# Attention scores from 32-row stripes of TensorE's array, one PSUM bank each, with 616-column softmax operations

**Profile.** The page is one execution under the profiler, slowest core; times in us unless marked ns, Lnnn a source line. Parts: engine busy times, 40 slices in busy tenths (PEclk is TensorE's granted clock), DMA queues, the critical chain, the costliest instruction groups (busy, mean ns, idle before and its releaser), DMA issues.

```text
span 93.0 us, 1359 instructions; the slowest of 8 cores (88.6 to 93.0 us)
## 1 busy us (share of the span) xinstructions
PE 76.7 (82%) x437; PEld 51.6 (55%) x438; DVE 63.7 (68%) x193; ACT 50.0 (54%) x116; POOL 20.7 (22%) x28
## 2 busy tenths in 40 slices
PE   5958944999899708994898987999799999699940
PEld 2247823698699505550664656987469464264410
DVE  1447941659879932899998999439843918889870
ACT  6032059658887577496585756865629851201100
POOL 0022000000042309079044000263113603800000
PEclk9999996558999996699999999999999659999999
DMA  2999505998999300000000000000000000000101
GB/s 56 207 261 270 176 7 196 379 382 276 314 278 247 148 0 0 0 0 0 0 7 0 0 0 0 0 0 0 0 7 0 0 0 0 4 0 0 56 0 56
DMA packets 2616, 7.74 MB, mean 83 GB/s; under 512 B 682, under 2 KB 1330, under 8 KB 1970
## 3 DMA queue, kind: packets, MB, share of 16 engines
q1 hardware_dynamic: 2610, 7.66, 27.0%
HBM read 7.40 MB, written 0.26 MB: 82 GB/s over the span
## 4 chain that ended last, share of the span: by engine, by line
PE 28%; DVE 24%; DMA 20%; SPq 14%; ACT 7%; issue 4%; DVEq 0%
DMA ew<-experts 20%; PE bank L503 8%; PE bank L413 5%; DVE e_acc L1012 4%; PE bank L426 3%; DVE a1t_row_max L823 3%; DVE a0t_probs L828 3%; SPq L319 3%; DVE f_hmax L923 3%; PE bank L445 3%; PE bank L398 2%; PE bank L361 2%; DVE f_hm L947 2%; ACT a0t_probs L615 2%; SPq L321 1%
## 5 line engine op out<-in xcount | busy, mean ns | idle before, releaser
L510 PE MATMUL bank<-warm 128*64 128x512 bf16 x40 | 11.8, 434 | 0.9 <-DVE minus_half L1021 0.9
L1162 POOL TENSOR_TENSOR ew_low<-ew,ew_high 128x512 f16<-128x512 f32 x8 | 9.3, 1168 | 5.8 <-ACT ew_high L600 5.8
L413 PEld LDWEIGHTS bank<-v_blocks,a0t_probsT 128*128 128x128 f32 x80 | 9.5, 192 | 0.2
L413 PE MATMUL bank<-v_blocks,a0t_probsT 128*128 128x51 f32 x80 | 9.4, 271 | 0.0
L386 PE MATMUL bank<-k_blocks,a0t_qT 128*128 128x308 f32 x16 | 6.5, 549 | 2.8 <-ACT a0t_qT L600 2.8
L510 PEld LDWEIGHTS bank<-warm 128*64 128x64 bf16 x40 | 4.3, 121 | 5.9 <-issue 2.8
L398 PE MATMUL bank<-first,a0t_probs 128*128 128x128 f32 x40 | 6.6, 314 | 1.0 <-ACT a0t_probs L615 1.0
L1012 DVE SCALAR_TENSOR_TENSOR e_acc<-bank,e_mix_w,e_acc 128x256 f32<-128x256 f32 x14 | 6.7, 481 | 1.2
L635 ACT ACTIVATE w_r<-w 128x512 f32<-128x512 f32 x8 | 4.9, 618 | 3.9 <-DMA w<-w 3.9
L398 PEld LDWEIGHTS bank<-first,a0t_probs 128*128 128x128 f32 x40 | 5.3, 164 | 1.9 <-issue 1.9
L600 ACT ACTIVATE ew<-ew 128x512 f32<-128x512 f32 x8 | 5.0, 623 | 2.3 <-DMA ew<-experts 2.3
(11 more groups left out here) (164 smaller groups left out, 160.3 us busy)
## 6 DMA issues: line engine op xcount, KB each, us to landing
w<-w SPq DMA_DIRECT2D x2, 1024.0 KB, 12.2
ew<-experts SPq DMA_DIRECT2D x2, 1024.0 KB, 18.0
layer_sb<-layer SPq DMA_DIRECT2D x1, 1024.0 KB, 17.4
b_sb<-b SPq DMA_DIRECT2D x1, 512.0 KB
first<-pack_a SPq DMA_DIRECT2D x1, 424.0 KB, 4.0
x_in<-x SPq DMA_DIRECT2D x2, 128.0 KB, 3.4
wq_sb<-wq SPq DMA_DIRECT2D x1, 256.0 KB, 4.8
wv_sb<-wv SPq DMA_DIRECT2D x1, 256.0 KB, 5.8
```

Source lines behind the costliest of these rows:

```text
L413: mm = pe.matmul(a.bank(3)[:, h * VW:(h + VH) * VW], a.probsT[:, c, :], v_blocks[a.layer][:, c, :, :].rearrange("p h w -> p (h w)"), start ...
L510: pe.matmul(bank[0:64, :], warm[:, :], warm[:, :].unsqueeze(1).to_broadcast([P, HALF // 64, 64]), start=True, stop=True)
L1162: G.tensor_tensor(ew_low[:, c, 2 * g:2 * g + 2, :].rearrange("p e n -> p (e n)"), ew[:, c, 2 * g:2 * g + 2, :].rearrange("p e n -> p (e n) ...
```

**Starting point.**

- time, median of 3 runs (lowest, highest): 93.51 us (92.45, 94.91)
- span of the profiled execution, slowest core (core 6): 93.0 us
- spans of the eight cores: 88.6 to 93.0 us
- TensorE matmul, VectorE, ScalarE, GpSimd busy: 82%, 68%, 54%, 22%
- score matmuls (L386), layer 0 and layer 1: 6.5 us and 5.0 us, 16 records each
- the chain that ended last, by engine: PE 28%, DVE 24%, DMA 20%, SPq 14%, ACT 7%

**Computes.**

```python
    def _L0_xattn_ref(query_states, key_states, value_states, Wq, Wk, Wv, Wo):
        ...
        scores = jnp.einsum('bhqd,bhkd->bhqk', q, k) * SCALE
        attn = jax.nn.softmax(scores, axis=-1)
        out = jnp.einsum('bhqk,bhkd->bhqd', attn, v)
...
    x = x + jnp.tanh(g_xattn[0]) * _L0_xattn_ref(_layernorm(x, axis=-1), ctx_1024, ctx_1024, L0_xattn_Wq, L0_xattn_Wk, L0_xattn_Wv, L0_xattn_Wo)
    x = x + jnp.tanh(g_ffn[0]) * _L0_ffn_ref(_layernorm(x, axis=-1), L0_ffn_w1, L0_ffn_b1, L0_ffn_w2, L0_ffn_b2)
    x = x + jnp.tanh(g_xattn[1]) * _L1_xattn_ref(_layernorm(x, axis=-1), ctx_1024, L1_xattn_W_q, L1_xattn_W_kv, L1_xattn_W_proj)
    x = x + jnp.tanh(g_ffn[1]) * _L1_ffn_ref(_layernorm(x, axis=-1), L1_ffn_router_w, L1_ffn_router_b, L1_ffn_expert_w, L1_ffn_expert_b)
```

**Patch.** The array is used as four stripes of 32 rows. A stripe holds the queries of two heads, and its matmul takes only those 32 rows and 2 x 77 = 154 columns of keys; four such matmuls, one per stripe, write four different banks, and eight of them (two halves of the heads, each with four stripes) make the scores of a tile. The columns moved in one matmul go from 308 to 154, and the number of score matmuls per tile from 4 to 8. The keys are kept as 154 instead of 616 columns per half; their mask is made on the chip by two small sums. The four banks of a tile are now one tensor, and a maximum, a subtraction and an exponential each cover 616 columns (154 of each bank), so there are two of each per tile instead of four. The first maximum waits for all eight score matmuls, and the first transpose of the probabilities waits until both subtractions are done. The steps' places in the lists of TensorE, ScalarE and VectorE change with it. Two semaphores of the experts become one.

```diff
@@ -24,9 +24,11 @@
 FC = F // P
 E = 8
 HALF = 512
-GROUPS = 4
-GH = H // GROUPS
-GK = GH * KEYS
+STRIPES = 4
+STRIPE = P // STRIPES
+SH = STRIPE // HD
+SK = SH * KEYS
+OK = STRIPES * SK
 HK = H * KEYS
 PC = -(-HK // P)
 VH = 3
...
@@ -207,8 +208,8 @@
             return ctx.enter_context(nc.semaphore(n))
 
 
-        banks = [[ctx.enter_context(nc.psum_tensor(f"bank{t}{i}", [P, HALF], F32)) for i in range(4)]
-                 for t in range(T)]
+        psum = [ctx.enter_context(nc.psum_tensor(f"bank{t}", [P, STRIPES, HALF], F32)) for t in range(T)]
+        banks = [[psum[t][:, i, :] for i in range(STRIPES)] for t in range(T)]
 
 
         x_in = [sb(f"x_in{t}", [P, D]) for t in range(T)]
...
@@ -244,7 +245,8 @@
         minus_magic = sb("minus_magic", [P, 1])
         seen = sb("seen", [P, 1])
         table = sb("table", [P, 3])
-        k_blocks = [sb(f"k_blocks{n}", [P, C, 8, KEYS]) for n in range(2)]
+        pair_mask = sb("pair_mask", [P, 2, SH])
+        k_blocks = [sb(f"k_blocks{n}", [P, C, SH, KEYS]) for n in range(2)]
         v_blocks = [sb(f"v_blocks{n}", [P, PC, VH, VW]) for n in range(2)]
         abs_sum = sb("abs_sum", [P, 2, 4])
         w_sum, w_mean, w_inv, w_deq = (sb(n, [P, 2]) for n in ("w_sum", "w_mean", "w_inv", "w_deq"))
...
@@ -257,6 +259,7 @@
 
 
         A0 = [Attention(sb, sem, 0, t, banks[t], x_in[t]) for t in range(T)]
+        all_scores = [psum[t][:, :, 0:C * SK].rearrange("p g (o n) -> p g o n", o=C) for t in range(T)]
         FF = [FeedForward(sb, sem, t, banks[t]) for t in range(T)]
         A1 = [Attention(sb, sem, 1, t, banks[t], FF[t].x_out, A0[t]) for t in range(T)]
         EX = [Experts(sb, sem, t, banks[t], banks[0][2 + t]) for t in range(T)]
...
@@ -374,18 +378,20 @@
                                        a.xT[:, k, :], start=(k == 0), stop=(k == C - 1))
                 mm.then_inc(a.s_q_psum, 1)
 
-            def scores(a, groups=range(GROUPS)):
+            def scores(a):
+
                 pe.wait_ge(a.s_qT, a.nth(1))
-                for g in groups:
-                    o = g // 2
-                    pe.wait_ge(s_k[a.layer], o + 1)
-                    if a.layer == 0 and a.t == 1 and a.score_bank[g] == 2:
-                        pe.wait_ge(s_v[0], 1)
-                    if a.layer == 1 and a.t == 0 and a.score_bank[g] == 3:
-                        pe.wait_ge(s_v1_copy, 1)
-                    pe.matmul(a.bank(g)[:, 0:GK], a.qT[:, o, :],
-                              k_blocks[a.layer][:, o, GH * (g % 2):GH * (g % 2 + 1), :].rearrange("p h k -> p (h k)"),
-                              start=True, stop=True).then_inc(a.s_scores, 1)
+                pe.wait_ge(s_k[a.layer], C)
+                if a.layer == 0 and a.t == 1:
+                    pe.wait_ge(s_v[0], 1)
+                if a.layer == 1 and a.t == 0:
+                    pe.wait_ge(s_v1_copy, 1)
+                for o in range(C):
+                    for g in range(STRIPES):
+                        rows = slice(g * STRIPE, (g + 1) * STRIPE)
+                        pe.matmul(all_scores[a.t][:, g, o, :], a.qT[rows, o, :],
+                                  k_blocks[a.layer][rows, o, :, :].rearrange("p h k -> p (h k)"),
+                                  start=True, stop=True, tile_position=(g * STRIPE, 0)).then_inc(a.s_scores, 1)
 
             def probs_turn(a):
...
@@ -393,7 +399,8 @@
                     chunks = range(4 * b, min(4 * b + 4, PC))
                     last_row = min(P * (chunks[-1] + 1), HK) - 1
                     pe.wait_ge(s_fixed, 6)
-                    pe.wait_ge(a.s_probs, a.nth(last_row // GK + 1, 4))
+                    pe.wait_ge(a.s_shifted, a.nth(C, C))
+                    pe.wait_ge(a.s_probs, a.nth(last_row // OK + 1, C))
                     for n, c in enumerate(chunks):
                         mm = pe.transpose(a.bank(b)[:, n * P:(n + 1) * P], a.probs[:, c * P:(c + 1) * P], ident)
                     mm.then_inc(a.s_probsT_psum, 1)
...
@@ -522,11 +529,10 @@
             query(A0[1])
             pe.wait_ge(s_wv0, 16)
             values(0, banks[1][3])
-            scores(A0[1], (0, 1))
             value_rows(0, banks[1][2])
             probs_turn(A0[0])
+            scores(A0[1])
             weight_sum(0, A0[0].bank(3)[:, H * VW:H * VW + PIECES])
-            scores(A0[1], (2, 3))
             pe.wait_ge(s_mean[0], 1)
             weigh(A0[0])
             keep_warm(2, banks[0][3])
...
@@ -557,18 +563,16 @@
             keep_warm(2, banks[1][3])
             query(A1[0])
             keep_warm(1, banks[1][3])
-            scores(A1[0], (0, 1))
             hidden_turn(FF[1])
-            scores(A1[0], (2, 3))
+            scores(A1[0])
             ff_out(FF[1])
             probs_turn(A1[0])
             query_turn(A1[1])
             weigh(A1[0], range(4))
             query(A1[1])
             weigh(A1[0], range(4, PC))
-            scores(A1[1], (0, 1))
+            scores(A1[1])
             heads_turn(A1[0])
-            scores(A1[1], (2, 3))
             attn_out(A1[0])
             keep_warm(3, banks[0][0])
             probs_turn(A1[1])
...
@@ -611,8 +615,8 @@
 
                 if g == 0:
                     act.wait_ge(a.s_rstd, a.nth(1))
-                act.wait_ge(a.s_shifted, a.nth(g + 1, 4))
-                nc.scalar.activation(a.probs[:, g * GK:(g + 1) * GK], a.probs[:, g * GK:(g + 1) * GK], ACT.Exp,
+                act.wait_ge(a.s_shifted, a.nth(g + 1, C))
+                nc.scalar.activation(a.probs[:, g * OK:(g + 1) * OK], a.probs[:, g * OK:(g + 1) * OK], ACT.Exp,
                                      scale=a.rstd[:, 0:1]).then_inc(a.s_probs, 1)
 
             def probs_turned(a, b):
...
@@ -702,27 +706,23 @@
                 copy(pick[:, n * KEYS:(n + 1) * KEYS], ident[0:KEYS, 0:KEYS]).then_inc(s_pick, 1)
             query(A0[0])
             turned(A0[1])
+            query(A0[1])
+            soft(A0[0], 0)
+            value_high(0, banks[1][3])
+            soft(A0[0], 1)
             weight_abs(0, 0)
             weight_abs(0, 1)
-            soft(A0[0], 0)
-            soft(A0[0], 1)
-            query(A0[1])
-            soft(A0[0], 2)
-            value_high(0, banks[1][3])
-            soft(A0[0], 3)
             weight_abs(0, 2)
             weight_abs(0, 3)
             act.wait_ge(s_gates_in, 32)
             nc.scalar.activation(gates[:, :], gates[:, :], ACT.Tanh).then_inc(s_gate, 1)
-            soft(A0[1], 0)
             probs_turned(A0[0], 0)
             probs_turned(A0[0], 2)
+            soft(A0[1], 0)
             weight_abs(1, 0)
+            weight_abs(1, 1)
             soft(A0[1], 1)
-            weight_abs(1, 1)
             weight_abs(1, 2)
-            soft(A0[1], 2)
-            soft(A0[1], 3)
             weight_abs(1, 3)
             heads_turned(A0[0])
             ternary(0, 0)
...
@@ -755,10 +755,9 @@
             turned(A1[0])
             query(A1[0])
             nc.scalar.activation(table[:, 2:3], ones[:, 0:1], ACT.Exp)
-            soft(A1[0], 0)
             hidden_turned(FF[1])
-            for g in range(1, GROUPS):
-                soft(A1[0], g)
+            for o in range(C):
+                soft(A1[0], o)
             probs_turned(A1[0], 0)
             probs_turned(A1[0], 2)
             turned(A1[1])
...
@@ -766,8 +765,8 @@
             query(A1[1])
             expert_high(3)
             heads_turned(A1[0])
-            for g in range(GROUPS):
-                soft(A1[1], g)
+            for o in range(C):
+                soft(A1[1], o)
             probs_turned(A1[1], 0)
             probs_turned(A1[1], 2)
             expert_turned(EX[0])
...
@@ -799,8 +798,8 @@
 
                 for o in range(C):
                     dve.wait_ge(s_k_psum[0], o + 1)
-                    V.tensor_tensor(k_blocks[0][:, o, :, :], src[o].unsqueeze(1).to_broadcast([P, 8, KEYS]),
-                                    key_mask[0].unsqueeze(2).to_broadcast([P, 8, KEYS]), ALU.mult).then_inc(s_k[0], 1)
+                    V.tensor_tensor(k_blocks[0][:, o, :, :], src[o].unsqueeze(1).to_broadcast([P, SH, KEYS]),
+                                    pair_mask[:, 0, :].unsqueeze(2).to_broadcast([P, SH, KEYS]), ALU.mult).then_inc(s_k[0], 1)
 
             def value_blocks(src):
...
@@ -818,24 +817,26 @@
                 V.tensor_scalar(a.centred[:, :], a.x_in[:, :], a.mean_var[:, 0:1], None, ALU.subtract).then_inc(a.s_stats, 1)
                 V.tensor_scalar(a.var_eps[:, :], a.mean_var[:, 1:2], EPS, None, ALU.add).then_inc(a.s_stats, 1)
 
-            def row_max(a, g):
-                dve.wait_ge(a.s_scores, a.nth(g + 1, 4))
-                V.tensor_reduce(a.row_max[:, GH * g:GH * (g + 1)], a.bank(g)[:, 0:GK].rearrange("p (h k) -> p h k", h=GH),
+            def pair_masks():
+
+                for n in range(2):
+                    V.tensor_reduce(pair_mask[:, n, :], key_mask[n].rearrange("p (g j) -> p j g", j=SH), AX.X,
+                                    ALU.add).then_inc(s_pair_mask, 1)
+
```

(77 more changed lines are left out.)

**Outcome.** The kernel now needs 8.1% more time.

The changed kernel took 100.04 us (median of 4 runs, 99.66 to 100.89) beside 93.65 us for the kernel before: ratio 1.081, 95% interval 1.073 to 1.089. It is slower by 6.4 us by these medians. Some executions of these kernels fall into a slower state, with a lower granted clock on some cores; every ratio here leaves them out, which is why 1.081 is more than 100.04 / 93.65 (1.068), and of the two experiments without a ratio the runs to compare are 95.86 us (layer 0's gaps filled) and 97.31 and 98.25 us (layer 1's order put back alone).

What follows compares the result with a forecast made beforehand. Layer 1 was taken to decide, with its softmax on VectorE's chain: 93.5 + 0.7 is 94.2 us, a little less if TensorE's freed time helps. Forecast 94.1 us, 8 times in 10 between 92.5 and 96.2 us.

Steps and rivals of the forecast that it cites:

- Layer 0 was put at zero: Layer 0: ScalarE's gain of 2 to 3 us counts zero at the end, behind the expert-weight wait until 33.07 us.
- Stripes together, or one after the other: Score matmuls in layer 1: the forecast assumed the four stripes run together, with tile 0's scores ending near 54.6 us.
- The rival of the prediction: Stripes run one after the other, delaying each first maximum by 1.2 us: 96.5 us; no chance of its own given.
- Layer 1's tile 0 put 0.7 us later: Layer 1, tile 0: softmax stands behind the feed-forward's transposes; last exponential at 58.2 us against 57.5 us.
- put at 0.71 us: VectorE softmax: time of one 616-column operation, by the line through 0.385 us at 308 and 0.60 us at 512 columns.
- put at even: Layer 1, tile 1: 2.8 us of softmax operations for 3.1 us, but the first maximum waits for all scores: no change.
- The faster rival: TensorE's list rather than VectorE sets layer 1's stages: 2 us saved for both tiles, 91.5 us; no own chance given.

**Why the prediction was wrong.**

**The main cause.** The kernel became slower because TensorE, with less to do and with longer waits in the new order, fell to half of its clock. The score matmuls of a tile shrank to 0.81 us (half of them had taken 1.20 us before), but VectorE's softmax operations of a tile, run in a row, take 3.2 us as before, and now they begin only when all scores are there. The mean granted clock, median of the cores, went from 0.94 to 0.90. With 31 bf16 matmuls on constant data put into TensorE's gaps, the order untouched and no wait shortened, the time fell from 1.081 to 1.029 times that of the kernel before (95.58 beside 92.86 us). With layer 1's old order for tile 0 as well, it was 93.11 us, 1.004 times. So of 8.1 points, 5.2 are the clock in the gaps. The 2.5 points of the order in layer 1 are two things: 0.9 us in tile 0's own stage, and 1.7 us in the last stage, where the clock no longer fell. The second is a gain over a loss that the kernel before had too in its profile (18.89 us there, 17.51 us with the gaps filled and the order put back), so the order in layer 1 accounts for about 1 us of what the change itself cost.

**Layer 0 was put at zero.** This step failed, and in sign. The prediction counted what ScalarE would gain in layer 0, 2 to 3 us, and set it against the wait for the expert weights, which land at 33.07 us; that something in layer 0 could become later was no term of the sum. It never walked VectorE's new list. There the mean of the first feed-forward weight had moved behind tile 1's two maxima and two subtractions. On core 0, where both kernels began at the same point, VectorE read the weight sum, the mean's first step, at 22.9 instead of 19.6 us, and the product with the values, which waits for that, began at 23.1 instead of 20.3 us. A wait of 2.2 us there, 0.9 us just ahead of it and 1.6 us before the value rows left TensorE with 0.36 us of work from 20 to 22 us. The granted clock then was 0.50 from 24 to 32 us, and the product took 4.51 us instead of 2.33, as on all the other cores. Layer 0's stage grew by 4.2 us (31.16 for 26.95, medians of the cores), which used up the slack before the expert weights and more. With 17 constant matmuls in layer 0's gaps the product started as late but took 2.43 us, and the stage was 27.86 us: 3.3 of the 4.2 us were clock.

The Trainium skill, "TensorE: Matmul & The Clock Gate", section "Part 1: The HAM clock gate", says that a gate passes half of the array's clock pulses unless TensorE has been busy of late. The traces agree: the slow stretches behind the gaps show 0.50, and the one in layer 0 ends at 33.2 us on core 0, with TensorE at work without a gap since 23.1 us. The 0.81 on cores 0 to 3 of the kernel before (from 75 us on, with TensorE busy 4.00 of 4.00 us) is something else; no run here shows what sets it.

**Repairing the wait alone helps layer 0 by half, and the time hardly.** With the mean put back in its old place the product started 2.4 us sooner and layer 0's stage fell by 2.2 of the 4.2 us, yet the kernel still took 98.75 us (1.076 times before). On core 1 the next gap was 1.9 us, for tile 0's heads, because VectorE was in tile 1's softmax; then 0.8 us for the second weight's sums. The clock was 0.54 from 26 to 28 us. Four smaller softmax steps had been spread among these tasks before; two wide ones cannot be interleaved as finely. That this is why the gaps come is argued from the lists; no run had the fine steps with the stripes.

**Stripes together, or one after the other.** The prediction took them to run together and gave 96.5 us if they did not. They do run together. With full rows in the same places (and the wide keys that these need) a tile's scores took 2.27 us, with stripes 0.81, and the kernel 108.28 us instead of 100.04. The rival of the prediction had a time nearer to the truth than the forecast, by a mechanism that is not there. The Trainium skill, "TensorEngine Tiling (Array Packing)", section "Key Properties", says that tiles load and multiply independently in parallel; the trace agrees, at 2.8 times (2.27 / 0.81) for four stripes.

**Layer 1's tile 0 put 0.7 us later.** The mechanism was right and the size nearly: its stage grew from 9.80 to 10.85 us, and putting the scores and the first maximum and subtraction ahead of the feed-forward's transposes again gave 0.9 us. The rest is the price of a 616-column operation. It was put at 0.71 us, by a line whose second point was an operation of another kind (0.60 us at 512 columns, writing bf16), and four of them measured 3.17 us from the first one's start to the last one's end, 0.79 us each. The 0.3 us that this adds is also what tile 1 lacks, put at even and 0.26 us longer. What the sum had no term for was again the clock, on three of the eight cores: on core 0 TensorE stood idle for 2.44 us before the transposes of the probabilities, which then took 2.40 us, and that core's stage was 11.84 us (13.64 us on core 6).

**The faster rival, 91.5 us if TensorE's list sets the stages.** It would have saved time by making TensorE's work less. The chain gives it a false look of being right: TensorE was 28% of it before and 51% after. Most of that is the wait for the expert weights, which left the chain; from 34 us on TensorE's part grew from 26 to 32 us on the slowest cores, with stretches at half clock in it. Less work alone gave no time back, since what ended the waits was VectorE and ScalarE.

**What stays open.** The old order in layer 1 brings 1.7 us more in the last stage (17.51 for 19.19 us), where the clock no longer falls behind the router; the runs show that it does not fall, not why so small a shift decides it. Each kernel has one profile, so how often each core falls in that stage is known only from its eight cores. Filling layer 0 alone took 95.11 to 98.68 us; only the fastest of these was profiled, so where the others lost time was not seen. Stripes in the old order with 308-column operations were not run: with a bank per stripe, a maximum over one half of the heads would read banks that TensorE still writes.

**What to carry to other kernels.**

When a change shortens the work of an engine whose clock depends on its activity, count the idle time that it leaves, not only the busy time that it saves: here 1.6 us less work per tile and a product that started 2.8 us later on core 0 cost over 4 us in one stage. Walk every engine's list as it will run, above all for small steps (a mean, a scale) that moved behind wide ones and that a long operation elsewhere waits for. To tell a clock loss from a wait, fill the gap with work on constants and leave the waits as they are: if the time comes back, it was the clock.

**What the runs showed of the hardware.**

- A TensorE stretch can read as fully busy while it loses time: 2.00 of 2.00 us busy at clock 0.50 in four successive stretches of layer 0. The granted clock has to be read beside the busy share.
- Several gaps with little work between them (1.6, 0.9 and 2.2 us) brought the clock down to 1.2 GHz for over 8 us on core 0; filled with 17 bf16 matmuls it held 1.00 through the same stretch there, and the product behind the gap took 2.43 instead of 4.51 us on all eight cores.
- A third level of the clock stands in one profile: 0.81 on cores 0 to 3 of the kernel before, for 12 to 14 us at the end, with TensorE busy 4.00 of 4.00 us. Their last stage took 18.9 to 19.0 us, where cores at full clock took 17.5.
- Eight fp32 matmuls of 154 columns in four 32-row stripes ran 2.8 times as fast as the same eight matmuls on all 128 rows (0.81 for 2.27 us).
- Joining two 308-column operations of VectorE into one of 616 columns gave nothing where they stand in a row: they start 0.385 us apart, two in 0.77 us, and the wide ones take 0.79 us each (four in 3.17 us).
